# Events that let the scatters of two expert layers go, and the place of five shared units in layer 1, in a two-layer gated kernel on one core

### What is the reference?

```
x = x + tanh(g_xattn[0]) * L0_xattn(layernorm(x), ctx)      # 16 heads, fake-quantised
x = x + tanh(g_ffn[0])   * L0_ffn(layernorm(x))             # 32 experts, top 8, + shared
x = x + tanh(g_xattn[1]) * L1_xattn(layernorm(x), ctx, ctx) # 8 heads
x = x + tanh(g_ffn[1])   * L1_ffn(layernorm(x))             # 32 experts, top 6, + shared

# L1_ffn
scores = sigmoid(x @ gate_w); topk_w, topk_i = top_k(scores, 6)
routed = sum over the 6 chosen experts e: w_e * (silu(x @ wg[e]) * (x @ wu[e])) @ wd[e]
shared = silu(x @ sg) * (x @ su) @ sd
```

### What does the change do?

The change has four parts. No arithmetic is added or removed.

1. Layer 0's leftover scatters. Before, 34 to 47 wait for the 1st to 14th silu of the layer, 48 to 55 for the 16th to 23rd, and 56 to 63 for none. Now most wait for an earlier silu than they did, four of them (34, 41, 45 and with the last two 62 and 63) for none, and two for events of the last pair's choice. `norm_rstd` stands ahead of 41 instead of 40.
2. Layer 1's scatters. Before, 30 to 45 wait for the 1st to 16th silu, all others wait for no event but their pair's rows and places. Now 0 to 8 alternate between the event of `exp1` (`cx["exp"]`) and that of `turned1` on ACT (`cx["pT_a"]`) of the attention steps 11 to 15, 9 to 14 wait for the last events of the attention and of pair 2's choice, 15 to 33 for the silu events (1st to 16th) with three events of pair 3's choice among them, and 34 to 47 for none. `rstd2(2)` stands behind scatter 8 instead of 10, `rstd2(3)` behind 15 instead of 17.
3. Units 0 to 4 of layer 1's 16 shared units move from the loop behind the choice into it: 0 to 2 behind the last attention step, 3 and 4 between the steps of pair 3's choice. `spread(1)` and the tables move by four units.
4. On DVE the second half of `place` for the pairs 2 and 3 moves behind `tile_out1`.

```diff
 # PE
-                    elif at == 2 and 0 <= u < NT // 2:
+                    if i == 2 * NT + 3:
+                        for j in range(3):
+                            ffn(1, j)
+                    elif 2 * NT + 4 <= i < 2 * NT + 6:
+                        ffn(1, i - 2 * NT - 1)
+                    if at == 2 and 0 <= u < NT // 2:
                         rank(1, u)
-                for i in range(LAST[1] - FIRST[1] + 2):
-                    if i == 4:
+                for i in range(5, LAST[1] - FIRST[1] + 2):
+                    if i == 8:
                         spread(1)
 # ACT
+                    if i == 2 * NT + 5:
+                        ffn(1, 3)
...
+                    if i == 2 * NT + 3:
+                        for j in range(3):
+                            ffn(1, j)
 # DVE
-                    elif at == 1 and 0 <= u < NT // 2:
+                    elif at == 1 and 0 <= u < 2:
                         place(2, 1, u)
                         place(3, 1, u)
...
+                    if at == 1 and 2 <= u < NT // 2:
+                        place(2, 1, u)
+                        place(3, 1, u)
+                    if i == 2 * NT + 3:
+                        for j in range(3):
+                            ffn(1, j)
+                    elif 2 * NT + 5 <= i < 2 * NT + 7:
+                        ffn(1, i - 2 * NT - 2)
 # POOL, layer 0
-                    if j == 40:
+                    if j == 41:
                         norm_rstd(pool, step, 6, 3, cn[0]["stats"], cn[0]["rstd"])
-                    if j < 48:
-                        pool.wait_ge(cf["s"], j - sent + 1)
-                    elif j < 56:
-                        pool.wait_ge(cf["s"], j - 48 + 16)
+                    elif sent < j < 44:
+                        pool.wait_ge(cf["s"], j - sent - (j > 41))
+                    elif j == 44:
+                        pool.wait_ge(cp["route_sb"], turn_no(0, 3))
+                    elif 46 <= j < 50:
+                        pool.wait_ge(cf["s"], j - 37)
+                    elif j == 50:
+                        pool.wait_ge(cp["rep"], 1)
+                    elif 51 <= j < 62:
+                        pool.wait_ge(cf["s"], j - 38)
                     scatter(0, j)
 # POOL, layer 1
-                    if 30 <= i < 46:
-                        pool.wait_ge(cf["s"], FIRST[1] + i - 29)
+                    if i < 9 and i % 2 == 0:
+                        pool.wait_ge(cx["exp"], 12 + i // 2)
+                    elif i < 9:
+                        pool.wait_ge(cx["pT_a"], 10 + i // 2)
+                    elif i < 12:
+                        pool.wait_ge(cx["pT_a"], i + 5)
...
+                    elif i == 14:
+                        pool.wait_ge(cp["ranked"], turn_no(1, 2))
+                    elif i < 18:
+                        pool.wait_ge(cf["s"], FIRST[1] + i - 14)
+                    elif i == 18:
+                        pool.wait_ge(cp["x_sb"], turn_no(1, 3))
...
+                    elif i < 34:
+                        pool.wait_ge(cf["s"], FIRST[1] + i - 17)
                     scatter(1, i)
-                    if i == 10:
+                    if i == 8:
                         rstd2(2)
-                    elif i == 17:
+                    elif i == 15:
                         rstd2(3)
```

More of the change, by code:

```diff
@@ L1289, in _ @@
                         turned1(i - 2)
-                for i in range(LAST[1] - FIRST[1] + 2):
+                for i in range(4, LAST[1] - FIRST[1] + 2):
                     ffn(1, i)
@@ L1664, in _ @@
                         place(1, 1, u)
-                for i in range(LAST[1] - FIRST[1] + 2):
-                    if i == 1:
+                for i in range(5, LAST[1] - FIRST[1] + 2):
+                    if i == 5:
                         tables(0, 1)
-                    elif i == 5:
+                    elif i == 9:
                         tables(1, 1)
@@ L1756, in _ @@
                 for i in range(NT * TOP[1]):
-                    if 30 <= i < 46:
-                        pool.wait_ge(cf["s"], FIRST[1] + i - 29)
+                    if i < 9 and i % 2 == 0:
[4 more added lines that the diff above has]
+                        pool.wait_ge(cx["pT_a"], i + 5)
+                    elif i == 12:
+                        pool.wait_ge(cp["route_sb"], turn_no(1, 2))
+                    elif i == 13:
+                        pool.wait_ge(cx["inv"], NT)
+                    elif i == 14:
[4 more added lines that the diff above has]
+                        pool.wait_ge(cp["x_sb"], turn_no(1, 3))
+                    elif i == 19:
+                        pool.wait_ge(cf["s"], FIRST[1] + 4)
+                    elif i == 20:
+                        pool.wait_ge(cp["route_sb"], turn_no(1, 3))
+                    elif i == 21:
+                        pool.wait_ge(cf["s"], FIRST[1] + 5)
+                    elif i == 22:
+                        pool.wait_ge(cp["ranked"], turn_no(1, 3))
+                    elif i < 34:
+                        pool.wait_ge(cf["s"], FIRST[1] + i - 17)
                     scatter(1, i)
-                    if i == 10:
+                    if i == 8:
                         rstd2(2)
-                    elif i == 17:
+                    elif i == 15:
                         rstd2(3)
```

### Where does the old version spend its time?

One profiled execution on the slowest core, in us unless ns is written; L12 is line 12 of the kernel. 1 busy time (PEld: TensorE's weight loads), 2 busy tenths in 40 slices (PEclk: granted clock), 3 DMA queues, 4 the chain that ended last, 5 costly groups with the idle time before them and its releaser, 6 DMA issues.

```text
span 946.7 us, 20250 instructions
## 1 busy us (share of the span) xinstructions
PE 755.2 (80%) x5719; PEld 549.9 (58%) x5719; DVE 532.5 (56%) x1323; ACT 438.6 (46%) x1058; POOL 479.7 (51%) x530
## 2 busy tenths in 40 slices
PE   6657787878788757999999999548855769999965
PEld 4525454545456544777777777425533558777744
DVE  5989879779694522444444343277652435444425
ACT  3567776666664112444444444246641115556540
POOL 4817665888786361334333433284334554555540
PEclk9869986755757987999999999857876689999987
DMA  8919999999999935656656666377017435555536
GB/s 287 355 21 173 166 152 183 205 191 227 187 187 252 339 130 156 192 186 200 200 179 196 191 190 193 142 286 274 28 52 150 149 118 175 183 175 178 170 128 270
DMA packets 222101, 175.53 MB, mean 185 GB/s; under 512 B 146714, under 2 KB 200938, under 8 KB 220970
## 3 DMA queue, kind: packets, MB, share of 16 engines
q1 hardware_dynamic: 207994, 132.52, 55.6%
q0 software_dynamic: 13728, 41.17, 12.0%
q10 hardware_dynamic: 272, 0.52, 0.2%
HBM read 87.92 MB, written 52.69 MB: 149 GB/s over the span
## 4 chain that ended last, share of the span: by engine, by line
PE 45%; DMA 13%; issue 10%; DVE 8%; POOL 8%; ACT 6%; SPq 2%; another core or an unknown queue 1%; POOLq 0%; DVEq 0%; ACTq 0%
PE psum L974 16%; PE psum L1007 12%; DMA pT<-p 6%; POOL p L1683 4%; ACT e L1155 4%; PE psum L940 4%; PE psum L986 3%; DMA W<-in_wffn 3%; DMA W<-y_dram 2%; DMA xs<-xs_dram 1%; PE psum L835 1%; DVE nmax L1302 1%; PE psum L962 1%; PE psum L1066 1%; POOL xs_dram L1696 1%
## 5 line engine op out<-in xcount | busy, mean ns | idle before, releaser
L1706 POOL DMA_INDIRECT y_dram<-ybuf,idxi x174 | 166.9, 959 | 227.3 <-ACT ybuf L1204 177.1
L1481 DVE COPY hT<-psum 88x256 f32<-88x256 f32 (+2 forms) x214 | 74.3, 347 | 230.1 <-PE psum L986 106.2
L974 PE MATMUL psum<-W,xTs 128*128 x696 | 195.8, 404 | 0.3 <-issue 0.3
L1155 ACT ACTIVATE e<-psum,nmax 128x1024 f32<-128x1024 f32 x128 | 142.5, 1113 | 67.7 <-POOL p L1683 44.1
L1302 DVE TENSOR_REDUCE nmax<-psum 128x1 f32<-128x1024 f32 x128 | 152.7, 1219 | 33.9 <-PE psum L835 21.4
L1683 POOL TENSOR_SCALAR p<-e 128x1024 f16<-128x1024 f32 x128 | 133.5, 1043 | 67.0 <-ACT e L1155 37.8
L1696 POOL DMA_INDIRECT xs_dram<-xaug,posi x112 | 110.1, 983 | 61.0 <-issue 31.2
L1194 ACT ACTIVATE sg<-psum 128x176 f32<-128x176 f32 (+2 forms) x214 | 61.1, 285 | 155.2 <-PE psum L974 80.8
L1204 ACT ACTIVATE ybuf<-psum,dot 128x256 f32<-128x256 f32 x174 | 82.3, 473 | 108.4 <-PE psum L1007 93.5
L835 PE MATMUL psum<-kstack,qstack 128*128 128x512 bf16 x256 | 104.7, 504 | 32.9 <-ACT e L1155 29.0
L974 PEld LDWEIGHTS psum<-W,xTs 128*128 128x128 f32 x696 | 115.7, 192 | 22.2 <-issue 1.9
(11 more groups left out here) (223 smaller groups left out, 1147.4 us busy)
## 6 DMA issues: line engine op xcount, KB each, us to landing
xs<-xs_dram SPq DMA_DIRECT2D x174, 160.0 KB
W<-in_wffn SPq DMA_DIRECT2D x15, 1024.0 KB, 10.9
xs_dram<-zeros SPq DMA_DIRECT2D x2, 5120.0 KB, 26.5
oT<-in_wffn SPq DMA_DIRECT2D x96, 88.0 KB
osb_v<-in_wffn SPq DMA_DIRECT2D x94, 88.0 KB
W<-y_dram SPq DMA_DIRECT2D x6, 1024.0 KB, 6.5
W<-y_dram SPq DMA_DIRECT2D x8, 768.0 KB, 9.1
W<-in_wffn SPq DMA_DIRECT2D x4, 768.0 KB
```

The source lines that it names most:

```text
L974: last = pe.matmul(out, xTs[:, n % 2, k, :], Wv[layer][:, k, :, :, bass.DynSlice(of_block[q][0], 1), :], start=k == 0, stop=k == KD - 1)
L1155: act.activation(e[:, s % 2, :], bank(s_bank(s), 2), ACT.Exp, bias=nmax[:, s % S_RING:s % S_RING + 1], accum_out=esum[:, t, head:head + 1] ...
L1706: pool.indirect_dma_start(y_dram[layer][:, :], bass.IndirectOffsetOnAxis(idxi[:, slot:slot + 1], 0), ybuf[:, b % Y_RING, :], None).then_in ...
```

### How fast was the old version?

| | |
|---|---|
| time, median of 3 runs | 951.56 us (951.18 to 954.29) |
| the profiled execution's own time | 948.49 us |
| its span, first to last instruction | 946.7 us |
| mean granted clock of PE, share of full speed | 0.843 |
| PE busy | 755.2 us, 80% of the span |
| POOL busy | 479.7 us, 51% |

### What happened to the run time?

Change in run time: -1.7%.

The changed kernel took 936.23 us, median of 4 runs (935.22 to 938.82), beside 952.28 us before in the same comparison (951.18 to 954.29, 4 runs); the ratio is 0.9834, 95% interval 0.9802 to 0.9866. The forecast was 937, 14.6 us under the 951.56 known then; beside the 952.28 of this comparison the kernel is 16.05 faster. Its profiled execution took 935.22 us with a span of 933.5, 13.2 less than before. In a later comparison it had 0.9847 (0.9809 to 0.9884).

The account below looks back on a forecast made before the run. Both routed stages begin 5.0 us behind POOL's last scatter, held by silus in layer 0 and norms in layer 1. Layer 0's -7.6 and layer 1's -7.0 make -14.6: 937 us from 951.56, own range 931 to 943, overall 929 to 949.

Parts of the forecast that it names:

- Layer 0, forecast -7.6: Layer 0's last scatter starts at 346.45 in place of 354.03, and PE's routed start moves with it: -7.6 us.
- none should run late: Layer 0's earlier scatters have earlier events and POOL has room, a paced one taking 0.96 of 1.41 us.
- The two stalls and the norm of pair 2, forecast -12.1 + 1.5 + 1.2 = -9.4: Layer 1's attention: pacing removes stalls (-12.1), first scatters still without gaps (+1.5), `rstd2(2)` behind a waiting scatter (+1.2).
- Third stall and five units, forecast -7.2 - 7.0 + 1.4: Layer 1: third burst's silu stall goes (-7.2), five units leave the tail (-7.0), last pair's chain lengthens (+1.4).
- the 2.8 us of `tile_out1`: Layer 1's last pair: sum no longer waits behind `place`, -2.8 us, eaten by `rstd2(3)` waiting for scatters 14 and 15.
- the term of -7.0: Layer 1: five of sixteen shared units leave the tail, 1.41 us each, -7.0 us.
- The tail, +15.2: Layer 1: fourteen scatters instead of two stand behind the 16th silu, last one 18.5 us behind it, before 3.3: 15.2 worse.
- The reading that the length of the gap has no price: PE's first routed matmuls take 0.35 us each after 13.71 as after 7.79 us of idle; 2 us left either way.
- The third rival: No burst is the cause, layer 1's three stalls stay, last scatter 10.8 us later: sum +3.2, 954.8 us; chance 0.08.
- The first rival: Layer 1: the attention's two stalls stay, the third goes; sum -4.0, 947.5 us; chance 0.15.
- the second: No stall is left in layer 1 and the norms don't wait; sum -19.9, 931.7 us; chance 0.14.
- the fourth: Layer 0's gain doesn't come, because something else holds its first routed block: 944.6 us; chance 0.05.

Follow-up runs that it names:

- e7: Kernel before with a longer POOL filler (a power) ahead of each of layer 1's scatters 0 to 29, no event or order changed: 941.91 us, ratio 0.9900.
- e6: Kernel before with only the five shared units and `place` moved as in the change, all scatters as before: 954.02 us, ratio 1.0002.
- e3: Kernel before with only layer 1's scatters 0 to 14 on the new events, no unit moved, layer 0 as before: 937.18 us, ratio 0.9910.
- e1: Kernel before with only layer 0's new scatter waits, layer 1 as before: 943.69 us, ratio 0.9942.
- e4: Kernel before with one memset on POOL ahead of each of layer 1's scatters 0 to 29, spacing still 1.27 us: 948.79 us, ratio 1.0003.
- e5: Kernel before with layer 0's scatters 40 to 63 waiting for no silu, so 24 back to back: 947.43 us, ratio 0.9952.
- v3: Changed kernel's unit order, two POOL tensor operations per scatter (layer 0's 40 to 60, layer 1's 0 to 41) replacing events: 928.90 us, 0.9784 against before.
- v2: Changed kernel's unit order, two or three POOL memsets per scatter replacing events in both layers: 952.90 us (0.9991) and 948.11 us (0.9941) against before.

### Why was the prediction right?

The mechanism held, and the total came out within 1 us. Part of that is luck, as the steps show. In the profiles:

- *Layer 0, forecast -7.6.* The last scatter came 5.2 us earlier. The step that was off is "none should run late": the 23rd silu came at 345.58 and not at 343.37. Scatter 59, which waits for the 21st, starts at 343.81 behind 1.68 us of wait for that silu. The 21st itself (343.26) starts 1.3 us behind the end of its matmuls (342.00), where the one before it follows by 0.04 us, and that is beside five scatters 1.26 to 1.33 us apart (336.05 to 341.18): the new list made a short burst. That this burst held it up is likely by the other runs, but no run tests it alone. The seventh silu was already 1.1 us later than before, but in the profiles with the old list it varies by more than that.
- *The two stalls and the norm of pair 2, forecast -12.1 + 1.5 + 1.2 = -9.4.* From the sum at 681.02 to the last at 719.05 it took 38.0 us before; now, from 670.63 to 698.10, 27.5: -10.6. `rstd2(2)` starts at 691.36, 1.3 us behind its statistics (DVE's last `mv` ends at 690.05), as forecast, but that delayed no sum. That the cause is the burst, which before rested on coincidences, is shown by e7.
- *Third stall and five units, forecast -7.2 - 7.0 + 1.4.* From the last sum to the 16th silu it was 52.1 us and is 39.4: -12.7, where the three terms make -12.8. `rstd2(3)` starts 8.6 us behind the last sum where it was 8.2, so the 2.8 us of `tile_out1` were eaten as forecast. The total is right, its split is not: the step that failed is the term of -7.0, which prices the five units by themselves. Alone they give nothing (e6), and e3 reaches the routed start as early without them.
- *The tail, +15.2.* 3.3 us from the 16th silu to the last scatter before, 18.2 now: +14.9. PE starts 4.9 us behind it.
- *What was not in the sum.* Layer 1's start is 11.8 us better from its first sum's place, not 7.0, mostly since the attention's first half took 34.6 us in this profile and 38.0 before, ahead of any changed scatter there. It also varies where nothing in it is changed: 36.7 in e1, 34.6 in e7, and 36.6 in the second profile of the changed kernel. That part is luck. Layer 0's routed stage took 1.8 us less up to that sum. Layer 1's routed blocks then took 139.9 us (760.64 to 900.50) and not 134.2 (779.44 to 913.64): 5.7 us given back. In the fourteen profiles this stage took 134.2 to 139.9, with 134.7 in e4 and 139.1 in e6, whose scatters are those of before in every respect that matters there, and the one profile of before is the lowest of all. Of the 5.7 us, 1.9 are busy time of PE (129.5 to 131.4, at a granted clock of 0.99 and 0.98), the rest idle time. I can't tie it to the change; where it comes from stays open. The reading that the length of the gap has no price was too short, two to four matmuls: in the first 6 us of these blocks the granted clock was 0.69 after 7.79 us of idle and 0.53 after 22.89.

So these errors, -7.0 against -11.8 and -7.6 against -5.2, and the stages that vary by 3 to 6 us from profile to profile, cancelled to a good part. The third rival (954.8), that no burst is the cause, is refuted for this kernel: e7 puts only fillers between POOL's DMAs and takes 1.0% of the time away, in waits for PE's updates, and e4's fillers, which leave the spacing, take nothing. The prediction drew that rival from the Trainium skill, "SBUF — State Buffer", section "Who interferes with whom", by which PE and ACT wait on nobody. That section is about ports of SBUF, and no run here shows a conflict of ports; what fails is the step from it to bursts that cost nothing. The first rival falls with the scores' waits, the second since a stall of 3.34 us was left, the fourth with 353.81.

### What carries over to other kernels?

Where an engine waits for a releaser that the profile can't name, look at what other engines issue at that moment, and at whether the wait ends with it. In this kernel a burst of indirect DMAs that POOL issued without gaps held up ACT and DVE where they waited for PE. Where a profile shows the same, issue them a little further apart, with a filler that is measured in the profile and not assumed. And count work moved off a stalled stretch only together with the stall: alone, it may return nothing.

### What did the runs show of the hardware that was not expected?

- PE's semaphore updates are seen late beside indirect DMAs that POOL issues back to back, 1.265 us from start to start: 8.3 us in the kernel before (PE done at 688.04, ACT at 696.33), 9.9 in e5 (328.61 and 338.55), 14.7 in e6 (736.91 and 751.61). It is still so at 1.29 us. At 1.64 and 1.83 us shorter delays were left, the longest at the `inv` behind the attention's last sum, 1.3 us in v3 and 3.0 in e7. Beside silu-paced scatters of 1.41 us a silu follows its matmuls by 0.03 to 0.04 us. It is so with PE at 2.4 GHz too. What holds them up isn't shown; since the profile models where a matmul ends, it can't tell a late update from a late end either. DVE's waits for PE end with ACT's (736.95 and 736.91 in e3). Nor does every short run of such scatters do it: in e3 the seven from 751.74 to 759.40 ran beside four silus that came 1.4 to 1.6 us apart.
- Ahead of layer 0's routed blocks any idle time of PE cost alike, and none cost less. Windows around layer 0's routed start (from, to, length, busy time of PE, PEld, DVE, ACT and POOL with counts, granted clock, DMA share, GB/s), first of before after 13.71 us of idle, then of the changed kernel after 6.31, then of e5 with none:

```profile
359.00:365.00 6.00, 4.95 (x13) 3.11 (x14) 0.77 (x3) 1.08 (x3) 0.00 (x0) 0.50 0.63 186
```
```profile
354.00:360.00 6.00, 5.00 (x14) 3.15 (x14) 1.16 (x4) 1.08 (x3) 0.00 (x0) 0.50 0.62 185
```
```profile
356.00:362.00 6.00, 5.52 (x29) 3.94 (x27) 3.01 (x11) 1.97 (x7) 0.00 (x0) 1.00 0.57 173
```

After either gap the granted clock is 0.50, that is 1.2 GHz, for these 6 us, and PE does 13 and 14 instructions; without a gap it is at 2.4 GHz and does 29. From first to last routed matmul, layer 0 took 243.9 us before, 242.2 after and 236.8 in e5; over all profiles it is 242.2 to 244.8 in the eleven with 6.3 to 14.2 us of idle, and 236.8 to 237.2 in the three with none (e5 and both of v2). That is why e5 was faster than before in spite of its stall. Layer 1 doesn't show it: 137.0 and 139.3 us without idle time in v2, within the 134.2 to 139.9 of the others.
